# RWKV block on one core: the low-part subtractions of the k and v mixes go from VectorE to GpSimd

## The chip, the cores and the metric

The kernel runs on one core of a Trainium2 chip. Its engines are TensorE (PE, matmul), VectorE (DVE), ScalarE (ACT), GpSimd (POOL) and SyncE (SP, which issues the DMAs). They run on their own and wait for one another by semaphores. The metric is the device time of one launch in microseconds (us); less is better.

## The reference

The input is x with 8 batches of 1024 tokens and 512 channels. It is normalised and modulated, and the attention part mixes each token with the one before it, in three ways, for k, v and r:

```python
xx = jnp.pad(x, ((0, 0), (1, 0), (0, 0)))[:, :-1]
xk = x * time_mix_k + xx * (1.0 - time_mix_k)
xv = x * time_mix_v + xx * (1.0 - time_mix_v)
xr = x * time_mix_r + xx * (1.0 - time_mix_r)
k = jnp.einsum('btc,dc->btd', xk, Wk)
v = jnp.einsum('btc,dc->btd', xv, Wv)
sr = jax.nn.sigmoid(jnp.einsum('btc,dc->btd', xr, Wr))
w = -jnp.exp(time_decay)
rwkv = sr * _wkv(w, time_first, k, v)
return jnp.einsum('btc,dc->btd', rwkv, Wo)
```

`_wkv` is a recurrence over the tokens with a running maximum, a numerator and a denominator. Behind it a feed-forward part (normalise, 512 to 4096, gelu, back to 512) works on 2048 tokens.

## The kernel before, in words

**Two parts.** The attention part takes some 990 us, the feed-forward part the rest; the change touches the attention part alone. The order of every engine's instructions is written out by hand, and each instruction that depends on another engine waits on a semaphore's count.

**Steps.** The attention part works in 16 steps (`s`) of 512 tokens, two to a batch. A step's 512 channels are 4 chunks of 128 partitions; the recurrence takes them in two pairs, so there are 32 units (`u`), two to a step. A batch's code is written once with `h` = 0 and 1 for its two steps; the first and the last batch stand outside the loop. While VectorE works through the recurrence of step `s`, the same code makes ready the mixes of step `s + 1` (`ahead`) and finishes the residual of step `s - 1` (`behind`).

**The mixes.** ScalarE writes x times the mix factor into `whole` (`mixprods`, L345); VectorE adds the shifted part (`add_shifted`, L710, one instruction per chunk). `whole` has two halves: one for k, the other first for v and then for r.

**The split.** The projections for k and v are made of three matmuls each (L526 to L528): high by high, high by low, low by high. The high part `mix_hi` is a copy in a rounded type (ScalarE, `mix_leading`, L355); the low part `mix_lo` is `whole` minus `mix_hi` (`mix_rest`, L717). Each such instruction takes two chunks (128 partitions by 1024 elements), so a step has four: two for k, two for v. `mixhi_ready` releases each, and each counts `mixlo_ready` up by one.

**Who waits for `mix_lo`.** TensorE waits for both of k's before the k projection of the next step and for both of v's before the v projection (L516). ScalarE waits for k's two before it writes k's half of `whole` anew (L335), and for all four before it writes r's product over v's half (L341):

```python
if m == 2:
    act.wait_ge(mixlo_ready, s * 2 * SPLIT + 4)
```

**What stands around `mix_rest` on VectorE.** In the second unit of a step VectorE runs `denominator_states` (L748, two scans), `aggregate` (L677), `mix_rest` for k's first half, `weighted_values` (L754), `mix_rest` for k's second half, `numerator_states` (L760, two scans), four `add_shifted` for v (L710), two `residual` (L814, which read PSUM and SBUF), both `mix_rest` for v, `neg_mean_rstd` (L685, which waits for ScalarE's `rstd`, L310), and `outputs` (L768, L772). ScalarE makes `rstd` behind both copies of `mix_leading` for v.

GpSimd does nothing in the attention part but its first constants (L286 to L290); in the feed-forward part it clears `y` with four memsets (L1170).

Of the kernel before, what the change touches and what calls it, by code (L numbers as in the profile page):

```python
# [21 lines left out]
ALU = mybir.AluOpType  # L22
# [8 lines left out]
CT = C // P  # L31
ST = 512
TT_ = ST // P
STEPS = B * T // ST
# [7 lines left out]
SPLIT = 2  # L42
# [3 lines left out]
def attention(nc, io, per, scratch, out):  # L46
# [6 lines left out]
    with ExitStack() as ctx:  # L53
        def sb(name, shape, dt=F32):
            return ctx.enter_context(nc.sbuf_tensor(name, shape, dt))

        def sem(name):
            return ctx.enter_context(nc.semaphore(name))
# [11 lines left out]
        mix_hi = sb("mix_hi", [P, SPLIT, CT, ST], F32R)  # L70
        mix_lo = sb("mix_lo", [P, SPLIT, CT, ST], F32R)
        whole = sb("whole", [P, 2, CT, ST])
        mix = [whole[:, 0], whole[:, 1], whole[:, 1]]
# [87 lines left out]
        mixhi_ready = sem("mixhi_ready")  # L161
        mixlo_ready = sem("mixlo_ready")
# [121 lines left out]
        @block.gpsimd  # L284
        def _(pool):
            pool.memset(per["ident"][:], 0.0).then_inc(ident_zero, 1)  # L286
            pool.memset(per["eps"][:], EPS).then_inc(eps_ready, 1)

            pool.wait_ge(ident_zero, 1)
            pool.affine_select(out=per["ident"][:], in_=per["ident"][:], compare_op=ALU.not_equal, fill=1.0, base=0,  # L290
                               pattern=[[-1, P]], channel_multiplier=1).then_inc(ident_ready, 1)

        @block.scalar
        def _(act):
# [369 lines left out]
        def _(dve):  # L664
            def stats(s, h, x_count, ts, old):

                if old:

                    dve.wait_ge(lnv_ready, s)
                dve.wait_ge(x_loaded[h], x_count)  # L670
                for t in ts:
                    nc.vector.bn_stats(bn6[:, t], xin[:, h, t]).then_inc(bn_ready, 1)

            def aggregate():

                for t in range(TT_):
                    nc.vector.bn_aggr(mv[:, t], bn6[:, t]).then_inc(mv_ready, 1)  # L677
# [20 lines left out]
            def batch_mod(b, wait_free):  # L698
                if wait_free:
                    dve.wait_ge(hT_ready, b * 8)  # L700
                nc.vector.tensor_copy(mod[:], per["modT"][:, bass.ds(b, 1), 0:2, :].rearrange("p o q c -> p (o q) c")
                                      ).then_inc(mod_ready, 1)

            def add_shifted(s, m, cs):

                for c in cs:
                    if m == 0 and c == 0:
                        dve.wait_ge(shift_ready, s + 1)
                    dve.wait_ge(mixprod_ready, s * 12 + 4 * m + c + 1)
                    nc.vector.scalar_tensor_tensor(out=mix[m][:, c], in0=hT[:, c, 0:ST],  # L710
                                                   scalar=per["one_less_mix"][:, m, c:c + 1], in1=mix[m][:, c],
                                                   op0=ALU.mult, op1=ALU.add).then_inc(mixsum_ready, 1)

            def mix_rest(s, m, ks):
                for k in ks:
                    dve.wait_ge(mixhi_ready, s * 2 * SPLIT + 2 * m + k // 2 + 1)
                    nc.vector.tensor_tensor(mix_lo[:, m, k:k + 2], mix[m][:, k:k + 2], mix_hi[:, m, k:k + 2],  # L717
                                            ALU.subtract).then_inc(mixlo_ready, 1)

            def state_start(u, p, h):  # L720

                st = state[:, p]
                if h == 0:
                    nc.vector.memset(st[:, 0, :, 0], NEG_HUGE).then_inc(init_ready, 1)
                    nc.vector.memset(st[:, 1:3, :, 0], 0.0).then_inc(init_ready, 1)
                else:
                    nc.vector.tensor_copy(st[:, 0, :, 0], st[:, 0, :, ST]).then_inc(init_ready, 1)
                    nc.vector.tensor_copy(st[:, 1:3, :, 0], st[:, 1:3, :, ST]).then_inc(init_ready, 1)
# [22 lines left out]
            def weighted_values(u, q):  # L751
                dve.wait_ge(v_ready, u + 1)
                dve.wait_ge(den_state, u * 2 + 2)
                nc.vector.tensor_tensor(ha[:], ha[:], vb[:, q], ALU.mult).then_inc(e2v_ready, 1)  # L754
# [61 lines left out]
            def transposed_weights(m):  # L816
                if m < SPLIT:
                    for c in range(CT):
                        dve.wait_ge(wt_hi_ready, 4 * m + c + 1)
                        nc.vector.tensor_tensor(per["wT_lo"][:, m, c, :], proj[2][:, c % 2], per["wT_hi"][:, m, c, :],  # L820
                                                ALU.subtract).then_inc(wt_lo_ready, 1)
                else:
                    for c in range(1, CT, 2):
                        dve.wait_ge(wt_in_psum, 4 * m + c + 1)
                        nc.vector.tensor_copy(per["wT"][:, m - SPLIT, c, :], proj[2][:, 1]).then_inc(wt_odd, 1)
# [38 lines left out]
            dve.wait_ge(const_ready, 3)  # L864
            add_shifted(0, 0, range(CT))
            transposed_weights(2)
            mix_rest(0, 0, (0, 2))
            add_shifted(0, 1, range(CT))
            transposed_weights(3)
            mix_rest(0, 1, (0, 2))  # L870
            stats(1, 1, 16, range(TT_), True)
            dve.wait_ge(bn_ready, 8)
            add_shifted(0, 2, range(CT))
# [16 lines left out]
            def batch(b, first, last):  # L890
                for h in range(2):
                    s = b * 2 + h
                    u = b * 4 + 2 * h
                    ahead = not (last and h == 1)
                    behind = not (first and h == 0)
                    if ahead:
                        if h == 1:
                            batch_mod(b + 1, True)
                        shift(s + 1, 1 - h, False)
                    if not last:  # L900
                        stats(s + 2, h, b * 16 + 32, range(0, 3), True)
                    denominator_states(u, 0)
                    weighted_values(u, 0)
                    if not last:
                        stats(s + 2, h, b * 16 + 32, range(3, TT_), True)
                    numerator_states(u, 0)
                    outputs(u, 0, 0)
                    state_start(u + 1, 1, h)
                    denominator(u)
                    full_denominator(u, 0)  # L910
                    log_plus_m(u)
                    running_max(u + 1, 1)
                    if h == 1:
                        gate_projection(b)
                    if ahead:
                        add_shifted(s + 1, 0, range(0, 2))
                    output(u, 0, 0, h, s, not first)
                    if ahead:
                        add_shifted(s + 1, 0, range(2, 4))
                    if not last:  # L920

                        dve.wait_ge(bn_ready, s * 4 + 12)
                    denominator_states(u + 1, 1)
                    if not last:
                        aggregate()
                    if ahead:
                        mix_rest(s + 1, 0, (0,))
                    weighted_values(u + 1, 1)
                    if ahead:
                        mix_rest(s + 1, 0, (2,))  # L930
                    numerator_states(u + 1, 1)
                    if ahead:
                        add_shifted(s + 1, 1, range(CT))
                    if behind:
                        residual(s - 1, range(0, 2))
                    if ahead:
                        mix_rest(s + 1, 1, (0, 2))
                    if not last:
                        neg_mean_rstd(s + 2, True)
                    outputs(u + 1, 1, 1)  # L940
                    if ahead:
                        state_start(u + 2, 0, 1 - h)
                        add_shifted(s + 1, 2, range(0, 1))
                    denominator(u + 1)
                    if ahead:
                        add_shifted(s + 1, 2, range(1, 2))
                    full_denominator(u + 1, 1)
                    if ahead:
                        add_shifted(s + 1, 2, range(2, 4))
                    log_plus_m(u + 1)  # L950
                    if ahead:
                        running_max(u + 2, 0)
                    output(u + 1, 1, 1, h, s, not first)
                    if behind:
                        residual(s - 1, range(2, 4))
                    else:
                        gates()
# [443 lines left out]
```

## Time and profile before

| | us |
|---|---|
| median of 3 runs | 1727.7 (1726.23 to 1727.92) |
| the profiled execution's own time | 1727.92, its span 1727.9 |
| busy: TensorE, VectorE, ScalarE, GpSimd | 1606.3, 1180.7, 1001.4, 8.0 |
| VectorE busy in the 850 us from 100 to 950 | 831.17 |

In the profile an instruction's busy time runs from its start to its end. Instructions of VectorE overlap at their edges by some 0.1 us, so the distance from one start to the next is a little less than the duration. A TensorE matmul of 512 columns takes 0.39 us in the rows but starts every 0.23 us, so TensorE's busy share overstates it. An idle time in square brackets names the instruction whose end released the engine.

### The profile page before, as it was taken

Reading aid. Unit: us, or ns where it says so; the run is one execution under the profiler, and the core shown is the slowest. Engines: PE = TensorE matmul, PEld = TensorE weight load, DVE = VectorE, ACT = ScalarE, POOL = GpSimd, SP = SyncE. Lnnn points to the kernel's source line nnn. Section 1 sums busy time; section 2 is a strip of 40 time slices with the busy share of each in tenths; the row PEclk is TensorE's granted clock in tenths of the full one; section 3 lists DMA queues with packets and bytes.
Section 4 is the critical chain, followed back from the end, with each engine's and each line's share of the span. In section 5 each row is a group of like instructions: output and inputs, shape, how many; then the busy total and the mean of one; then the engine's idle time right before and its main releaser. Section 6 shows DMA issues by size and latency. Waiting matters only on the chain. (4 is left out here: it accounts for less than half of the span.)

```text
span 1727.9 us, 17469 instructions
## 1 busy us (share of the span) xinstructions
PE 1606.3 (93%) x6085; PEld 1119.3 (65%) x6085; DVE 1180.7 (68%) x1473; ACT 1001.4 (58%) x1379; POOL 8.0 (0%) x11
## 2 busy tenths in 40 slices
PE   5989999989999999999998769999999999999997
PEld 3645565555555555555555258888888888888886
DVE  4899999999999999999999464323232323232335
ACT  4787888888888888888886274222222222222221
POOL 0000000000000000000000010000000000000000
PEclk9999999999999999999999989999999999999999
DMA  7001211122012101221021230101010101010212
GB/s 268 25 7 49 79 73 31 49 73 79 24 49 79 73 30 49 73 79 49 0 104 49 93 127 25 49 0 50 1 49 0 50 1 49 0 49 0 86 49 98
DMA packets 48279, 93.63 MB, mean 54 GB/s; under 512 B 3893, under 2 KB 3913, under 8 KB 48225
## 3 DMA queue, kind: packets, MB, share of 16 engines
q1 hardware_dynamic: 48224, 92.88, 15.3%
q8 instruction: 37, 0.61, 0.1%
q14 instruction: 18, 0.14, 0.0%
HBM read 71.87 MB, written 21.00 MB: 54 GB/s over the span
## 5 line engine op out<-in xcount | busy, mean ns | idle before, releaser
L1095 ACT ACTIVATE h_raw<-up 128x512 f32<-128x512 f32 x128 | 76.5, 598 | 469.8 <-PE up L1187 469.1
L1256 DVE TENSOR_TENSOR h_lo<-h_raw,h_hi 128x512 fp32r<-128x512 f32 x128 | 88.4, 692 | 242.5 <-ACT h_hi L1100 242.5
L526 PE MATMUL proj<-mix_hi,wT_hi 128*128 128x512 f32 x512 | 217.4, 425 | 37.1 <-DVE mix_lo L717 37.1
L549 PE MATMUL misc<-wo_ga,yT 128*128 128x512 f32 x512 | 230.6, 604 | 19.0 <-DVE wo_ga L806 17.9
L1266 DVE TENSOR_TENSOR y<-down,y 128x512 f32<-128x512 f32 x128 | 88.3, 691 | 211.3 <-PE down L1205 211.3
L531 PE MATMUL proj<-whole,wT 128*128 128x512 f32 x512 | 227.8, 598 | 3.9 <-DVE whole L710 3.9
L527 PE MATMUL proj<-mix_lo,wT_hi 128*128 128x512 f32 x512 | 206.8, 404 | 0.0
L528 PE MATMUL proj<-mix_hi,wT_lo 128*128 128x512 f32 x512 | 206.7, 404 | 0.0
L1185 PE MATMUL up<-xT_hi,w_hi 128*128 128x512 f32 x512 | 200.4, 391 | 5.5 <-issue 3.9
L1203 PE MATMUL down<-w_hi,h_hi 128*128 128x512 f32 x512 | 199.3, 389 | 0.9 <-ACT h_raw L1127 0.9
L1187 PE MATMUL up<-xT_hi,w_lo 128*128 128x512 f32 x512 | 199.8, 390 | 0.0
L1186 PE MATMUL up<-xT_lo,w_hi 128*128 128x512 f32 x512 | 199.7, 390 | 0.0
L1205 PE MATMUL down<-w_hi,h_lo 128*128 128x512 f32 x512 | 199.2, 389 | 0.0
L1204 PE MATMUL down<-w_lo,h_hi 128*128 128x512 f32 x512 | 199.2, 389 | 0.0
L549 PEld LDWEIGHTS misc<-wo_ga,yT 128*128 128x128 f32 x512 | 97.6, 193 | 142.3 <-issue 129.4
L531 PEld LDWEIGHTS proj<-whole,wT 128*128 128x128 f32 x512 | 98.1, 192 | 116.0 <-issue 108.8
L526 PEld LDWEIGHTS proj<-mix_hi,wT_hi 128*128 128x128 f32 x512 | 99.2, 194 | 74.8 <-DVE mix_lo L717 27.9
L710 DVE SCALAR_TENSOR_TENSOR whole<-hT,one_less_mix,whole 128x512 f32<-128x512 f32 x192 | 134.9, 746 | 3.9 <-ACT whole L345 3.8
L345 ACT ACTIVATE whole<-hT,chan 128x512 f32<-128x512 f32 x192 | 124.0, 712 | 2.8 <-DVE mix_lo L717 2.8
L527 PEld LDWEIGHTS proj<-mix_lo,wT_hi 128*128 128x128 f32 x512 | 99.2, 194 | 25.1 <-issue 3.6
L528 PEld LDWEIGHTS proj<-mix_hi,wT_lo 128*128 128x128 f32 x512 | 98.8, 193 | 24.3
L1185 PEld LDWEIGHTS up<-xT_hi,w_hi 128*128 128x128 f32 x512 | 96.3, 188 | 27.2 <-issue 4.3
(125 smaller groups left out, 2421.8 us busy)
## 6 DMA issues: line engine op xcount, KB each, us to landing
xin<-in_x SPq DMA_DIRECT2D x16, 1024.0 KB, 5.3
xres<-in_x SPq DMA_DIRECT2D x16, 1024.0 KB, 7.3
ffn_wraw<-in_w SPq DMA_DIRECT2D x16, 1024.0 KB, 5.5
out<-xres SPq DMA_DIRECT2D x15, 1024.0 KB, 4.7
x<-out SPq DMA_DIRECT2D x4, 1024.0 KB, 7.8
out<-y SPq DMA_DIRECT2D x16, 256.0 KB, 2.0
y<-out SPq DMA_DIRECT2D x3, 1024.0 KB, 12.1
whole<-in_wmod SPq DMA_DIRECT2D x1, 2048.0 KB, 14.5
```

Of the source, the lines that this page charges most:

```text
L526: nc.tensor.matmul(proj[m][:, i], hi, mix_hi[:, m, c], start=(c == 0), stop=False)
L527: nc.tensor.matmul(proj[m][:, i], hi, mix_lo[:, m, c], start=False, stop=False)
L528: last = nc.tensor.matmul(proj[m][:, i], lo, mix_hi[:, m, c], start=False, stop=(c == CT - 1))
L531: last = nc.tensor.matmul(proj[m][:, i], per["wT"][:, m - SPLIT, c, d * P:(d + 1) * P], mix[m][:, c], start=(c == 0), stop=(c == CT - 1))
L549: last = nc.tensor.matmul(misc[:, t % 2], yT[:, h, c, t * P:(t + 1) * P], wo_ga[:, c], start=(c == 0), stop=(c == CT - 1))
L710: nc.vector.scalar_tensor_tensor(out=mix[m][:, c], in0=hT[:, c, 0:ST], scalar=per["one_less_mix"][:, m, c:c + 1], in1=mix[m][:, c], op0=AL ...
L1185: nc.tensor.matmul(up[:, f], hi, xT_hi[:, c, ts], start=(c == 0), stop=False)
L1186: nc.tensor.matmul(up[:, f], hi, xT_lo[:, c, ts], start=False, stop=False)
L1187: last = nc.tensor.matmul(up[:, f], lo, xT_hi[:, c, ts], start=False, stop=(c == CT - 1))
L1203: nc.tensor.matmul(down[:, t], hi, w2_hi[:, q, f], start=(f == 0), stop=False)
L1204: nc.tensor.matmul(down[:, t], hi, w2_lo[:, q, f], start=False, stop=False)
L1205: last = nc.tensor.matmul(down[:, t], lo, w2_hi[:, q, f], start=False, stop=(f == FT - 1))
```

## The change

The four subtractions of each step are issued by GpSimd, in a loop of its own over the steps, with the same operands, the same waits for `mixhi_ready` and the same counts of `mixlo_ready`. VectorE's calls of `mix_rest` go. No other engine's code is changed.

```diff
+            def mix_rest(s):
+                for m in range(SPLIT):
+                    for k in range(0, CT, 2):
+                        pool.wait_ge(mixhi_ready, s * 2 * SPLIT + 2 * m + k // 2 + 1)
+                        nc.gpsimd.tensor_tensor(mix_lo[:, m, k:k + 2], mix[m][:, k:k + 2], mix_hi[:, m, k:k + 2],
+                                                ALU.subtract).then_inc(mixlo_ready, 1)
+
+            mix_rest(0)
+            with pool.Fori(1, STEPS) as s:
+                mix_rest(s)
...
-            def mix_rest(s, m, ks):
-                for k in ks:
-                    dve.wait_ge(mixhi_ready, s * 2 * SPLIT + 2 * m + k // 2 + 1)
-                    nc.vector.tensor_tensor(mix_lo[:, m, k:k + 2], mix[m][:, k:k + 2], mix_hi[:, m, k:k + 2],
-                                            ALU.subtract).then_inc(mixlo_ready, 1)
...
-            mix_rest(0, 0, (0, 2))
...
-            mix_rest(0, 1, (0, 2))
...
-                    if ahead:
-                        mix_rest(s + 1, 0, (0,))
                     weighted_values(u + 1, 1)
-                    if ahead:
-                        mix_rest(s + 1, 0, (2,))
                     numerator_states(u + 1, 1)
                     if ahead:
                         add_shifted(s + 1, 1, range(CT))
                     if behind:
                         residual(s - 1, range(0, 2))
-                    if ahead:
-                        mix_rest(s + 1, 1, (0, 2))
```

VectorE before, in the second unit of a step; in brackets stands the semaphore that a row waits for:

```order
L748 SCALAR_TENSOR_TENSOR state<-state_bufs,state 128x512
L677 BN_AGGR mv<-bn 128x2 x4
L717 TENSOR_TENSOR mix_lo<-whole,mix_hi 128x1024 [waits mixhi_ready]
L754 TENSOR_TENSOR state_bufs<-state_bufs,vb 128x1024 [waits den_state,v_ready]
L717 TENSOR_TENSOR mix_lo<-whole,mix_hi 128x1024 [waits mixhi_ready]
L760 SCALAR_TENSOR_TENSOR state<-state_bufs,state 128x512 [waits e2v_ready]
L760 SCALAR_TENSOR_TENSOR state<-state_bufs,state 128x512
L710 SCALAR_TENSOR_TENSOR whole<-hT,one_less_mix,whole 128x512 [waits mixprod_ready] x4
L814 TENSOR_TENSOR xres<-misc,xres 128x512 [waits xres_loaded,o_in_psum] x2
L717 TENSOR_TENSOR mix_lo<-whole,mix_hi 128x1024 [waits mixhi_ready] x2
L685 SCALAR_TENSOR_TENSOR nmr<-mv,rstd 128x4 [waits rstd_ready,mv_ready,xn_ready]
L768 TENSOR_TENSOR vb<-out_weights,vb 128x1024 [waits ga_ready,e2v_ready]
```

VectorE at the same place of the changed kernel, whose line numbers are 11 higher down to the end of `add_shifted` in the file and 5 higher below it:

```order
L753 SCALAR_TENSOR_TENSOR state<-state_bufs,state 128x512
L688 BN_AGGR mv<-bn 128x2 x4
L759 TENSOR_TENSOR state_bufs<-state_bufs,vb 128x1024 [waits den_state,v_ready]
L765 SCALAR_TENSOR_TENSOR state<-state_bufs,state 128x512 [waits e2v_ready]
L765 SCALAR_TENSOR_TENSOR state<-state_bufs,state 128x512
L721 SCALAR_TENSOR_TENSOR whole<-hT,one_less_mix,whole 128x512 [waits mixprod_ready] x4
L819 TENSOR_TENSOR xres<-misc,xres 128x512 [waits xres_loaded,o_in_psum] x2
L696 SCALAR_TENSOR_TENSOR nmr<-mv,rstd 128x4 [waits rstd_ready,mv_ready,xn_ready]
L773 TENSOR_TENSOR vb<-out_weights,vb 128x1024 [waits ga_ready,e2v_ready]
```

The four rows of `mix_lo` are gone from VectorE and nothing else has moved there. GpSimd of the changed kernel, behind its constants, to the loop's end (REGISTER_ALU and the branch count the loop and the semaphores); before, nothing stood there:

```order
L297 TENSOR_TENSOR mix_lo<-whole,mix_hi 128x1024 [waits mixhi_ready] x4
L301 UNCONDITIONAL_BRANCH
L301 ISA
L297 TENSOR_TENSOR mix_lo<-whole,mix_hi 128x1024 [waits mixhi_ready]
L296 REGISTER_ALU
L297 TENSOR_TENSOR mix_lo<-whole,mix_hi 128x1024 [waits mixhi_ready]
L296 REGISTER_ALU
L297 TENSOR_TENSOR mix_lo<-whole,mix_hi 128x1024 [waits mixhi_ready]
L296 REGISTER_ALU
L297 TENSOR_TENSOR mix_lo<-whole,mix_hi 128x1024 [waits mixhi_ready]
L301 REGISTER_ALU
L301 COMPARE_AND_BRANCH
```

Four stand ahead of the loop (step 0), and four run in each of the 15 turns.

## Rows read from the trace of the kernel before

**Rows 1.** The page: its first line.
```profile
span 1727.9 us, 17469 instructions
```

**Rows 2.** Busy time of each engine in stretches (us from the start).
```profile
core 0: us, PE busy (x) PEld busy (x) DVE busy (x) ACT busy (x) POOL busy (x), PEclk, DMA share, GB/s
100.00:950.00 850.00, 783.74 (x2573) 473.01 (x2573) 831.17 (x967) 706.38 (x934) 0.00 (x0) 0.98 0.16 56
...
409.00:524.00 115.00, 106.64 (x351) 64.88 (x350) 113.04 (x135) 96.87 (x129) 0.00 (x0) 0.97 0.16 57
```

**Rows 3.** Groups of instructions: busy us, mean ns.
```profile
L717 DVE TENSOR_TENSOR mix_lo<-whole,mix_hi 128x1024 fp32r<-128x1024 f32 x64 | 76.3, 1213 | 0.0
```

**Rows 4.** Timeline of VectorE: start us, us.
```profile
434.65 2.46 DVE L748 TENSOR_TENSOR_SCAN state<-state_bufs,state 128x512 f32<-128x512 f32 x2 [0.79 <-ACT state_bufs L393]
437.03 0.35 DVE L677 BATCH_NORM_AGGREGATE mv<-bn 128x2 f32<-128x6 f32 x4
437.30 1.19 DVE L717 TENSOR_TENSOR mix_lo<-whole,mix_hi 128x1024 fp32r<-128x1024 f32 x1
438.41 1.22 DVE L754 TENSOR_TENSOR state_bufs<-state_bufs,vb 128x1024 f32<-128x1024 f32 x1
439.54 1.22 DVE L717 TENSOR_TENSOR mix_lo<-whole,mix_hi 128x1024 fp32r<-128x1024 f32 x1
440.68 2.45 DVE L760 TENSOR_TENSOR_SCAN state<-state_bufs,state 128x512 f32<-128x512 f32 x2
443.05 2.72 DVE L710 SCALAR_TENSOR_TENSOR whole<-hT,one_less_mix,whole 128x512 f32<-128x512 f32 x4
445.68 1.29 DVE L814 TENSOR_TENSOR xres<-misc,xres 128x512 f32<-128x512 f32 x2
446.88 2.36 DVE L717 TENSOR_TENSOR mix_lo<-whole,mix_hi 128x1024 fp32r<-128x1024 f32 x2
449.14 0.16 DVE L685 SCALAR_TENSOR_TENSOR nmr<-mv,rstd 128x4 f32<-128x4 f32 x1
449.22 1.23 DVE L768 TENSOR_TENSOR vb<-out_weights,vb 128x1024 f32<-128x1024 f32 x1
...
452.69 0.76 DVE L710 SCALAR_TENSOR_TENSOR whole<-hT,one_less_mix,whole 128x512 f32<-128x512 f32 x1
```

**Rows 5.** Timeline of ScalarE in the same stretch.
```profile
434.47 1.99 ACT L355 ACTIVATE mix_hi<-whole 128x1024 fp32r<-128x1024 f32 x2
...
444.48 1.06 ACT L355 ACTIVATE mix_hi<-whole 128x1024 fp32r<-128x1024 f32 x1 [0.32 <-DVE whole L710]
445.80 1.06 ACT L355 ACTIVATE mix_hi<-whole 128x1024 fp32r<-128x1024 f32 x1 [0.27 <-DVE whole L710]
446.77 0.28 ACT L308 ACTIVATE lnv<-mv,eps 128x4 f32<-128x4 f32 x1
447.08 0.20 ACT L310 ACTIVATE rstd<-lnv 128x4 f32<-128x4 f32 x1
```

**Rows 6.** Timeline of TensorE: k's first matmul of the next step.
```profile
440.89 0.49 PE L526 MATMUL proj<-mix_hi,wT_hi 128*128 128x512 f32 x1 [2.80 <-DVE mix_lo L717]
```

**Rows 7.** Timeline of GpSimd, whole span.
```profile
0.74 0.20 POOL L286 MEMSET ident<- 128x128 f32 x1 [0.29 <-POOLq L1387]
...
1.17 0.29 POOL L290 TENSOR_SCALAR_AFFINE_SELECT ident<-ident 128x128 f32<-128x128 f32 x1 [0.19 <-POOL ident L286]
1004.89 1.81 POOL L1170 MEMSET y<- 128x2048 f32 x1 [1003.42 <-PE down L1217]
1017.75 1.81 POOL L1170 MEMSET y<- 128x2048 f32 x1 [11.05 <-PE down L1217]
```

**Rows 8.** Timeline of VectorE beside these two memsets.
```profile
1005.85 0.69 DVE L1294 TENSOR_TENSOR xT_lo<-h_raw,xT_hi 128x512 fp32r<-128x512 f32 x1 [0.64 <-ACT xT_hi L1131]
...
1018.93 0.91 DVE L1287 TENSOR_SCALAR y<-y,ffn_rstd,ffn_nmr 128x512 f32<-128x512 f32 x1
```

**Rows 9.** All instructions of line 1287: count, min/median/max ns.
```profile
L1287 DVE TENSOR_SCALAR y<-y,ffn_rstd,ffn_nmr x8: 529/540/912, 1018.9 to 1026.9; 128x512 f32<-128x512 f32 x8
```

## The prediction, made before the changed kernel ran

> **What bounds the kernel now.** The page and the windows come first. The span is 1727.9 us [rows 1]; the profiled execution's own time is 1727.92, 0.2 above the median of 1727.7, so sums made against the span need no correction. In the 850 us from 100 to 950, which is the attention part without its ends, VectorE is busy 831 us and TensorE 784 by its rows, which overlap, so that this overstates it, ScalarE 706, GpSimd 0 [rows 2]. The reader is to see that in this part one engine is full: two steps take 115 us, of which VectorE works 113 [rows 2]. What VectorE sheds or takes on in a step is therefore what the step's length follows, until another engine's order stops it. The feed-forward part is not touched.
>
> Next I read VectorE's own row of instructions at the place of the change [rows 4]. From 434.65 to 450 it waits once, 0.79 us ahead of the scans; behind them one instruction follows another. The four subtractions stand at 437.30, 439.54 and 446.88 (two), and from each start to the next instruction's start they take 438.41 - 437.30 = 1.11, 440.68 - 439.54 = 1.14 and 449.14 - 446.88 = 2.26: 4.51 us in a step. The group has 64 of 1213 ns [rows 3].
>
> **What the change removes.** Sixty of the 64 stand in the 15 passes that make the mixes of steps 1 to 15, the other four in the start. VectorE sheds 15 x 4.51 = 68 us. That would be the gain if the same work cost nothing on GpSimd, if VectorE could use the time, and if the two engines did not disturb each other. None of the three holds.
>
> **What GpSimd takes for one.** GpSimd runs no instruction with two inputs before. Its rows [rows 7]: a memset of 128 elements per partition 0.20 us, of 2048 elements 1.81; so a written element costs (1.81 - 0.20)/1920 = 0.84 ns and the rest is about 0.1 us. The affine select reads and writes the same 128 elements in 0.29, so reading adds (0.29 - 0.20)/128 = 0.70 ns. A subtraction of 1024 elements writes once and reads twice. The lower bound, with all reading hidden under the writing, is 0.1 + 1024 x 0.84 = 0.96 us; the upper, with every pass at the writing pace, 0.1 + 3 x 1024 x 0.84 = 2.68. I take the sum of the parts, 0.1 + 1024 x (0.84 + 2 x 0.70) = 2.4 us, since the affine select shows that reading is not hidden. Four of them are 9.6 us in a step, which GpSimd, empty in a step of 57, has room for.
>
> The Trainium skill, GPSIMD Engine Reference, section 3 (Performance versus the Vector engine), gives 4497 ns for an addition of two inputs over 2048 elements on GpSimd and 2293 on VectorE. Half of the latter is 1.15, and the row here has 1.21 [rows 3]; half of the former would be 2.25 us, an estimate from that page, and the sum below would come to 1773 by it.
>
> **What is late next if the engines do not disturb each other.** For k the high parts are copied from 434.47, one per us [rows 5], so GpSimd would start at about 435.5 and end its two at 437.9 and 440.3. TensorE's first k matmul starts now at 440.89, behind the second subtraction [rows 6]: it would start 0.5 us earlier. VectorE would reach v's `add_shifted` 2.25 us earlier, and ScalarE would no longer wait the 0.32 and 0.27 ahead of v's copies, so its `rstd`, which now ends at 447.28, would end at 446.7 [rows 5]. But VectorE, with all 4.51 us shed, reaches `neg_mean_rstd` at 449.14 - 4.51 = 444.6, and stands there until 446.7. So of 4.51 us only 2.4 are left at this instruction. Behind it r's product waits for all four low parts: v's copies would end at 445.2 and 446.2, GpSimd's two at 447.6 and 450.0, ScalarE's first product at about 450.8, while the `add_shifted` for r that needs it comes at 452.69 now [rows 4]. That is 1.9 us a step, and it is the most that this order lets through: 15 x 1.9 = 28 us.
>
> **Whether they disturb each other** is the term that decides, and the trace of before has no case of two such instructions side by side. Its bounds: nothing, or VectorE standing still for the whole of each GpSimd instruction. Two rows are the nearest [rows 8]. A subtraction of VectorE at 1005.85 lies wholly inside GpSimd's memset of 1004.89 to 1006.70 and takes its usual 0.69. An instruction with one input and two per-partition scalars at 1018.93 meets the memset of 1017.75 to 1019.56 and takes 912 ns, where the median of its eight is 540 [rows 9]: it ends at 1019.84, 0.28 behind the memset. So there is something that both engines need, and the one that comes second can be held to the end of the other's instruction. The memset reads nothing; the moved subtraction reads two operands at once with VectorE's instructions, nearly all of which here read two from SBUF. Of the two rows I go by the one that was held, since it is the one whose engines wanted the same thing, and take the whole of each GpSimd instruction as lost to VectorE.
>
> The Trainium skill, SBUF — State Buffer, section Who interferes with whom, says that a VectorE instruction with two SBUF inputs conflicts with a GpSimd instruction that reads SBUF and not with one that only writes, and that the later one is blocked for the whole instruction. Both rows of this trace agree (0.69 unharmed beside a memset, 912 ns for an instruction of another kind); no row here shows the case of the rule itself. By it the share lost is one, as I take it, and against it stands only the rival of free running.
>
> **The sum.** What hides a GpSimd instruction is VectorE work that doesn't take two SBUF inputs. At this place that is `aggregate` (0.35) and the two `residual`, which read one operand from PSUM (1.2 from start to start) [rows 4]: 1.55 us. All else between 434.65 and 449.22 takes two. Placed by hand: GpSimd's first comes in at the scans' joint, 435.9 to 438.3, the second scan follows, the second GpSimd instruction runs from 439.6 to 442.0 with `aggregate` beside it, then `weighted_values`; v's `add_shifted` end at 448.1, the third runs from there with the residuals beside it, the fourth behind `neg_mean_rstd`, and `outputs` starts at about 453 instead of 449.22. Per step 4 x 2.4 - 1.55 - 4.51 = 3.5 us, times 15 is 53 us. TensorE's k then starts at 442.1, 1.2 later, and the step is 3.5 longer, so TensorE does not become the bound; ScalarE's product for r starts at 453.6, ahead of the `add_shifted` at 456. In the start, step 0's four are followed by r's product as well; VectorE waits there already and I put it at 1 us, between 0 and 4 x (2.4 - 1.2) = 5. Together 1727.9 + 53 + 1 = 1782. With 2.68 us an instruction the sum is 15 x (10.72 - 6.06) + 1 = 71, or 1799; with 0.96 it would be a gain, which the order above limits to 28. The point from which it decides is (4.51 + 1.55)/4 = 1.5 us an instruction.
>
> **The rivals.**
> 1. Free running: VectorE isn't slowed, and the gain is the 28 us above, 1700. For it speaks the unharmed subtraction at 1005.85; against it, that the memset reads nothing. It decides if VectorE loses less than 4.51 of the 9.6 - 1.55 = 8.05 exposed us, a share of 0.56. A GpSimd instruction under 1.5 us has the same sign.
> 2. A partial loss, each engine slowing the other without holding it. At a share of a half, VectorE loses 4.0 and sheds 4.5, near no change: 1710 to 1745 for shares from 0.4 to 0.7.
> 3. GpSimd starves: VectorE's instructions overlap at their edges [rows 4], so one might keep the other engine out until VectorE waits or runs an instruction with fewer inputs. Then GpSimd's first instruction begins at `aggregate`, 437.1, the second at the residuals, and k's matmuls start near 448 instead of 440.89 [rows 6]; v's two come behind `outputs`, and the last at about 456.5, so that `add_shifted` for r starts at 457.3 instead of 452.69: 4.6 us a step on VectorE and up to 7 on TensorE, 15 x 4.6 to 15 x 7 = 69 to 105, 1797 to 1833.
>
> **How the numbers follow.** Holding for the whole instruction 0.63 (of it 0.02 with an instruction short enough to gain), starving 0.10, partial 0.12 (a third each way), free running 0.15. A difference of 0.2%, 3.5 us, is about what a measurement of this kernel can tell from no change. Faster: 0.15 + 0.04 + 0.02 = 0.21. Same: 0.04. Slower: 0.75. The forecast is 1782; its own range, with instructions of 2.0 to 2.7 us, is 1757 to 1800. The range over the cases reaches from 1722, which leaves out free running and most of the partial gains, to 1815, which takes in half of starving.
>
> **What would show each step right or wrong.** GpSimd's rows: 64 subtractions, their duration against 2.4. VectorE's instructions with two inputs beside them: stretched to GpSimd's ends (holding), unharmed (free), or stretched in part. The residuals beside a GpSimd instruction should keep their 1.29 us for two. A step pair should take about 122 us instead of 115. A wait of VectorE at `neg_mean_rstd` for `rstd` of about 2 us would show free running; GpSimd's rows long, or late behind their releaser, with TensorE waiting at k for more than 5 us, would show starving. The forecast is wrong if GpSimd's duration is under 1.5 us or the exposed share under 0.56.

## The result, and the profile after

The changed kernel takes 1771.2 us (median of 4 runs, 1770.81 to 1773.19) against 1727.81 before: +43.4 us, a ratio of 1.0252 with a 95% interval of 1.0237 to 1.0266. It is slower. The forecast was 1782 in a range of 1722 to 1815.

The page after: the span, VectorE's and GpSimd's share, then the new group of GpSimd and the group of the scans it meets (columns: busy us, mean ns, idle us before).

```profile
span 1769.2 us, 17512 instructions
PE 1621.0 (92%) x6085; PEld 1128.3 (64%) x6085; DVE 1215.8 (69%) x1409; ACT 1003.1 (57%) x1379; POOL 192.8 (11%) x75
...
L297 POOL TENSOR_TENSOR mix_lo<-whole,mix_hi 128x1024 fp32r<-128x1024 f32 x64 | 184.8, 2908 | 762.5 <-ACT mix_hi L366 762.5
...
L753 DVE TENSOR_TENSOR_SCAN state<-state_bufs,state 128x512 f32<-128x512 f32 x64 | 124.3, 1983 | 18.2 <-ACT state_bufs L404 18.2
```

VectorE lost the 76.3 us of its 64 subtractions [rows 3], and yet its busy time rose from 1180.7 to 1215.8. So its other instructions became longer. Which, the timeline of VectorE after shows, at the place that answers to [rows 4] (start us, us):

```profile
449.50 4.52 DVE L753 TENSOR_TENSOR_SCAN state<-state_bufs,state 128x512 f32<-128x512 f32 x2 [0.79 <-ACT state_bufs L404]
453.94 0.35 DVE L688 BATCH_NORM_AGGREGATE mv<-bn 128x2 f32<-128x6 f32 x4
454.21 3.03 DVE L759 TENSOR_TENSOR state_bufs<-state_bufs,vb 128x1024 f32<-128x1024 f32 x1
457.28 2.46 DVE L765 TENSOR_TENSOR_SCAN state<-state_bufs,state 128x512 f32<-128x512 f32 x2
459.65 2.71 DVE L721 SCALAR_TENSOR_TENSOR whole<-hT,one_less_mix,whole 128x512 f32<-128x512 f32 x4
462.28 1.28 DVE L819 TENSOR_TENSOR xres<-misc,xres 128x512 f32<-128x512 f32 x2
463.92 0.74 DVE L696 SCALAR_TENSOR_TENSOR nmr<-mv,rstd 128x4 f32<-128x4 f32 x1 [0.35 <-ACT rstd L321]
464.58 1.21 DVE L773 TENSOR_TENSOR vb<-out_weights,vb 128x1024 f32<-128x1024 f32 x1
465.72 4.44 DVE L777 TENSOR_TENSOR state_bufs<-out_weights,state 128x2048 f32<-128x2048 f32 x1
...
470.22 0.74 DVE L721 SCALAR_TENSOR_TENSOR whole<-hT,one_less_mix,whole 128x512 f32<-128x512 f32 x1
```

And GpSimd's four subtractions at the same place:

```profile
450.44 2.50 POOL L297 TENSOR_TENSOR mix_lo<-whole,mix_hi 128x1024 fp32r<-128x1024 f32 x1 [41.61 <-ACT mix_hi L366]
...
452.90 3.26 POOL L297 TENSOR_TENSOR mix_lo<-whole,mix_hi 128x1024 fp32r<-128x1024 f32 x1
...
462.21 2.42 POOL L297 TENSOR_TENSOR mix_lo<-whole,mix_hi 128x1024 fp32r<-128x1024 f32 x1 [6.05 <-ACT mix_hi L366]
...
464.60 3.41 POOL L297 TENSOR_TENSOR mix_lo<-whole,mix_hi 128x1024 fp32r<-128x1024 f32 x1
```

Read the two together. GpSimd's first runs from 450.44 to 452.94, in the middle of two scans that took 2.46 and now take 4.52. GpSimd's second is issued at 452.90 and ends at 456.16: it waits in its turn until the scans end at 454.02, and then runs 2.14 us. `weighted_values`, issued at 454.21, takes 3.03 in place of 1.22 and ends 1.08 behind GpSimd. The third lies beside the two residuals, which keep their 1.28, and holds only `nmr`, 0.74 in place of 0.16, until its end. The fourth lets the first instruction of `outputs` pass, and the second takes 4.44 in place of 2.29. In these rows the engines take turns, one instruction each, and no such pair runs together. Held in this step: 2.06 + 1.81 + 0.58 + 2.15 = 6.60 us.

From the scans to r's first `add_shifted` it is now 470.22 - 449.50 = 20.72 us, and was 452.69 - 434.65 = 18.04 [rows 4]: 2.68 more. VectorE shed 4.51, so 7.19 came in: 6.60 of holding, 0.35 of waiting for `rstd`, and 0.24 where two instructions no longer overlap at their edges.

A batch's other step is held at another place. There GpSimd's first is issued ahead of the scans, so that both scans are held and `weighted_values` is not; first the changed kernel, then the kernel before:

```profile
389.52 2.89 POOL L297 TENSOR_TENSOR mix_lo<-whole,mix_hi 128x1024 fp32r<-128x1024 f32 x1 [41.83 <-ACT mix_hi L366]
...
392.37 3.27 POOL L297 TENSOR_TENSOR mix_lo<-whole,mix_hi 128x1024 fp32r<-128x1024 f32 x1
...
390.11 6.61 DVE L753 TENSOR_TENSOR_SCAN state<-state_bufs,state 128x512 f32<-128x512 f32 x2
...
396.91 1.19 DVE L759 TENSOR_TENSOR state_bufs<-state_bufs,vb 128x1024 f32<-128x1024 f32 x1
...
410.92 0.74 DVE L721 SCALAR_TENSOR_TENSOR whole<-hT,one_less_mix,whole 128x512 f32<-128x512 f32 x1
```
```profile
378.15 2.44 DVE L748 TENSOR_TENSOR_SCAN state<-state_bufs,state 128x512 f32<-128x512 f32 x2
...
396.07 0.74 DVE L710 SCALAR_TENSOR_TENSOR whole<-hT,one_less_mix,whole 128x512 f32<-128x512 f32 x1
```

The scans lose 4.17 us here; with 0.54 at `nmr` and 2.17 at the second instruction of `outputs` 6.88 us are held. The stretch takes 20.81 us, 17.92 before: 2.89 more.

From one copy of `mod` to the next (two steps) it is 120.32 us, 114.77 before: 5.55 more, as 2.68 + 2.89 say. That is 2.78 us a step, times 15 is 42.

TensorE's first k matmul waits 3.35 us for GpSimd, where it waited 2.80 for VectorE [rows 6]; in the batch's other step it waits 1.92. VectorE's own waits for TensorE at the residuals are 5.8 us in the whole run, 5.9 before, so it is not TensorE that makes the step longer. The row of the 3.35:

```profile
456.29 0.79 PE L537 MATMUL proj<-mix_hi,wT_hi 128*128 128x512 f32 x1 [3.35 <-POOL mix_lo L297]
```

### The profile page after: what moved, and what is told of

It reads as the page before. It is cut to its first block and busy times, and to the rows that moved or that the text cites. A ratio compares the mean times of both kernels' runs of the same rounds, so it can differ in the third digit from the quotient of the medians.

```text
span 1769.2 us, 17512 instructions
## 1 busy us (share of the span) xinstructions
PE 1621.0 (92%) x6085; PEld 1128.3 (64%) x6085; DVE 1215.8 (69%) x1409; ACT 1003.1 (57%) x1379; POOL 192.8 (11%) x75
## 5 line engine op out<-in xcount | busy, mean ns | idle before, releaser
L297 POOL TENSOR_TENSOR mix_lo<-whole,mix_hi 128x1024 fp32r<-128x1024 f32 x64 | 184.8, 2908 | 762.5 <-ACT mix_hi L366 762.5
L560 PE MATMUL misc<-wo_ga,yT 128*128 128x512 f32 x512 | 234.6, 613 | 29.3 <-DVE wo_ga L811 17.6
L537 PE MATMUL proj<-mix_hi,wT_hi 128*128 128x512 f32 x512 | 222.1, 434 | 40.7 <-POOL mix_lo L297 40.6
L753 DVE TENSOR_TENSOR_SCAN state<-state_bufs,state 128x512 f32<-128x512 f32 x64 | 124.3, 1983 | 18.2 <-ACT state_bufs L404 18.2
```

Source lines behind the costliest of these rows:

```text
L297: nc.gpsimd.tensor_tensor(mix_lo[:, m, k:k + 2], mix[m][:, k:k + 2], mix_hi[:, m, k:k + 2], ALU.subtract).then_inc(mixlo_ready, 1)
L537: nc.tensor.matmul(proj[m][:, i], hi, mix_hi[:, m, c], start=(c == 0), stop=False)
L560: last = nc.tensor.matmul(misc[:, t % 2], yT[:, h, c, t * P:(t + 1) * P], wo_ga[:, c], start=(c == 0), stop=(c == CT - 1))
```

## The experiments

Two theories stand against each other, with a third between them. **Holding**: an instruction of VectorE with two inputs from SBUF and a GpSimd instruction that reads SBUF do not run at once. **Lateness**: the low parts are ready later, and TensorE and ScalarE wait for them. **Sharing**: both engines slow each other in proportion. All ratios are to the kernel before.

**One half at a time.** In k_only GpSimd has k's two subtractions and VectorE keeps v's, with a semaphore for each; v_only is the reverse.

```diff
+                    nc.gpsimd.tensor_tensor(mix_lo[:, 0, k:k + 2], mix[0][:, k:k + 2], mix_hi[:, 0, k:k + 2],
+                                            ALU.subtract).then_inc(mixlo_side, 1)
...
-                        mix_rest(s + 1, 0, (0,))
...
-                        mix_rest(s + 1, 0, (2,))
```

> Only k's two subtractions of each step run on GpSimd; v's two stay on VectorE. Holding (a two-input VectorE instruction stands still while a GpSimd subtraction runs): the changed kernel's rows show about 2.1 and 1.8 us held beside k's two, against 2.25 shed, so +1.6 us a step, 15 steps: +25 us, about 1752. Lateness alone (the cost is that TensorE and ScalarE get the low parts later; VectorE is not held): all of TensorE's wait for low parts stands at k, so the whole loss of 43 us would be here, about 1771, with VectorE's rows at their usual lengths. Sharing (both engines slow in proportion): k's scans and weighted_values stretched by less than the GpSimd instruction's length, about 1740.

> Only v's two subtractions of each step run on GpSimd; k's two stay on VectorE. Holding: 0.6 us held at neg_mean_rstd and 2.15 at the second instruction of outputs, some 0.4 us of waiting for rstd, against 2.26 shed: +0.9 us a step, +13 us, about 1741; k_only and v_only together should give the whole loss of 43. Lateness alone: TensorE does not wait for v's low parts, so no loss, 1728 or less. Sharing: about 1730.

k_only took 1757.62 us, a ratio of 1.0172 (1.0155 to 1.0189), v_only 1742.66, 1.0084 (1.0067 to 1.0101). The two losses, 29.3 and 14.4, add up to 43.7, the change's 43.4. Lateness falls: it wanted all of it at k and none at v. The groups show that each half stretches its own neighbours alone; in k_only, the scans and the second instruction of `outputs`:

```profile
L760 DVE TENSOR_TENSOR_SCAN state<-state_bufs,state 128x512 f32<-128x512 f32 x64 | 124.2, 1982 | 18.1 <-ACT state_bufs L405 18.1
...
L784 DVE TENSOR_TENSOR state_bufs<-out_weights,state 128x2048 f32<-128x2048 f32 x32 | 73.1, 2285 | 0.0
```

and the same two in v_only:

```profile
L784 DVE TENSOR_TENSOR state_bufs<-out_weights,state 128x2048 f32<-128x2048 f32 x32 | 105.5, 3297 | 0.0
...
L760 DVE TENSOR_TENSOR_SCAN state<-state_bufs,state 128x512 f32<-128x512 f32 x64 | 78.7, 1271 | 18.2 <-ACT state_bufs L405 18.2
```

**The removal without the reading.** GpSimd clears the low parts instead of subtracting, so the low part of the mixes is left out of the product; its loop over the steps is written out.

```diff
-                        nc.gpsimd.tensor_tensor(mix_lo[:, m, k:k + 2], mix[m][:, k:k + 2], mix_hi[:, m, k:k + 2],
-                                                ALU.subtract).then_inc(mixlo_ready, 1)
+                        pool.memset(mix_lo[:, m, k:k + 2].bitcast(F32), 0.0).then_inc(mixlo_ready, 1)
```

> GpSimd sets the low parts to zero by a memset (0.96 us each by the rows) in place of the subtraction, so that the low part of the mixes is left out of the product; VectorE's four subtractions are gone as in the change. It measures what the removal is worth when GpSimd reads nothing. Holding by readers alone: no two-input VectorE instruction is stretched; the gain is what the order lets through, 1.9 to 2.4 us a step: 28 to 36 us, 1692 to 1700, with VectorE waiting about 2 us at neg_mean_rstd. Holding by any GpSimd instruction: scans and weighted_values stretched by 0.7 to 0.9 us beside the memsets, and a gain under 20 us.

1697.23 us, 0.9818 (0.9802 to 0.9835): -31.1. A memset is shorter than a subtraction (951 ns), so the price alone does not decide; the scans do, which keep 1271 ns though memsets lie beside them. VectorE's timeline shows what the order keeps of the 4.51 us a step: waits at `nmr` for `rstd` and at r's `add_shifted` for ScalarE's product.

```profile
475.80 2.46 DVE L751 TENSOR_TENSOR_SCAN state<-state_bufs,state 128x512 f32<-128x512 f32 x2
...
487.04 0.16 DVE L694 SCALAR_TENSOR_TENSOR nmr<-mv,rstd 128x4 f32<-128x4 f32 x1 [1.08 <-ACT rstd L319]
...
491.48 0.75 DVE L719 SCALAR_TENSOR_TENSOR whole<-hT,one_less_mix,whole 128x512 f32<-128x512 f32 x1 [0.90 <-ACT whole L354]
```

The same move thus has two prices: -31 where GpSimd only writes, +43 where it reads.

**The reading without the removal.** Three kernels keep VectorE's subtractions and add to GpSimd work on a buffer that nobody reads (512 elements, released by `mixhi_ready` in steps 1 to 15): subtractions of two constant inputs, copies of one, and pairs of memsets.

```diff
+                    nc.gpsimd.tensor_tensor(side[:], per["wT"][:, 0, 0], per["wT"][:, 0, 1], ALU.subtract).then_inc(mixlo_side, 1)
...
+                    nc.gpsimd.tensor_copy(side[:], per["wT"][:, 0, 0]).then_inc(mixlo_side, 1)
...
+                    pool.memset(side[:], 0.0).then_inc(mixlo_side, 1)
```

> The kernel before, with four added GpSimd subtractions in each of steps 1 to 15, of 512 elements, over weights that never change and into a buffer that nobody reads, released by the same semaphore as the low parts. No instruction of another engine waits for them. Holding: 4 x 1.15 us less the residuals' 1.2 and aggregate's 0.35 is about 3 us a step, +45 us, about 1773, and stretched VectorE rows. Lateness alone: no cost, 1728. Sharing: about half of holding, 1750.

> The kernel before, with four added GpSimd copies of 512 elements in each of steps 1 to 15, one input each, into a buffer that nobody reads. If one read is enough to hold: each copy of some 0.6 us holds VectorE for most of its length, 4 x 0.6 less the cover is about 1 us a step, +10 to +25 us, with stretched scans. If only two inputs at a time hold, or if the engines share, no loss, 1728.

> The kernel before, with eight added GpSimd memsets of 512 elements in each of steps 1 to 15, two behind each high part, into a buffer that nobody reads; together they keep GpSimd about as long as the side subtractions of 1.1 us. Only instructions that read hold VectorE: no loss, 1728 within 4 us, VectorE's scans and nmr at their usual lengths. Any GpSimd instruction holds: as side_sub, +45 us.

side_sub took 1772.82 us, 1.0255 (1.0237 to 1.0272); side_copy 1742.34, 1.0086 (1.007 to 1.0101); side_memset 1730.46, 1.0007 (0.9998 to 1.0017). No engine waits for any of this work, so +44.5 us is holding alone. Three groups of VectorE make up 43.9 of it: these scans 100.4 us for 78.7, the subtractions 84.4 for 76.3, `nmr` 16.6 for 2.5. In side_copy one input of GpSimd's is enough. The scans and `nmr` of one step in each, first side_sub, then side_copy:

```profile
451.93 3.43 DVE L759 TENSOR_TENSOR_SCAN state<-state_bufs,state 128x512 f32<-128x512 f32 x2 [0.79 <-ACT state_bufs L404]
...
468.17 1.25 DVE L696 SCALAR_TENSOR_TENSOR nmr<-mv,rstd 128x4 f32<-128x4 f32 x1
```
```profile
380.08 3.11 DVE L759 TENSOR_TENSOR_SCAN state<-state_bufs,state 128x512 f32<-128x512 f32 x2
...
395.23 0.58 DVE L696 SCALAR_TENSOR_TENSOR nmr<-mv,rstd 128x4 f32<-128x4 f32 x1
```

In side_memset eight memsets a step, 63.0 us of GpSimd in all, leave the scans at 1270 ns and `nmr` at 156; side_sub's 60 subtractions, at 1.30 us where nothing is in the way, are 78 us of work. Sharing falls with these rows: `nmr`, 0.16 us long, grows to 1.25 and ends at 469.42, with GpSimd's subtraction (466.08 + 3.32 = 469.40).

That subtraction also shows that the two engines do not always take turns. It was issued at 466.08, and yet VectorE's next subtraction, issued at 467.04, went ahead of it. In the last step of side_sub a subtraction issued at 948.48 is passed by three that VectorE issues at 949.38, 950.51 and 951.65:

```profile
948.48 6.59 POOL L299 TENSOR_TENSOR side<-wT 128x512 f32<-128x512 f32 x1
```
```profile
948.25 2.35 DVE L728 TENSOR_TENSOR mix_lo<-whole,mix_hi 128x1024 fp32r<-128x1024 f32 x2
950.51 1.21 DVE L779 TENSOR_TENSOR vb<-out_weights,vb 128x1024 f32<-128x1024 f32 x1
951.65 2.28 DVE L783 TENSOR_TENSOR state_bufs<-out_weights,state 128x2048 f32<-128x2048 f32 x1
953.85 1.24 DVE L738 COPY state<-state 128x2 f32<-128x2 f32 x1
```

VectorE's four instructions keep their lengths, and GpSimd's 1.30 us of work come only beside the small copy, which is held until GpSimd ends at 955.07. Which engine goes next when both wait is not settled by these runs.

**Versions meant to gain.** If holding is the rule, GpSimd is free where VectorE reads one operand. chunk_beside gives it only chunk 0 of v's subtraction, whose time is beside the two residuals:

```diff
+                nc.gpsimd.tensor_tensor(mix_lo[:, 1, 0:1], mix[1][:, 0:1], mix_hi[:, 1, 0:1], ALU.subtract
+                                        ).then_inc(mixlo_side, 1)
...
-                        mix_rest(s + 1, 1, (0, 2))
+                        mix_rest(s + 1, 1, (0, 2), 1)
```

> A version meant to gain: the kernel before, with one quarter of v's subtraction (chunk 0, 512 elements) on GpSimd in steps 1 to 15, where VectorE runs the two residuals next, which read only one operand from SBUF. Holding: GpSimd's 1.1 us lie beside the residuals' 1.2 and cost VectorE nothing or 0.1; VectorE sheds 0.55 us a step: -6 to -8 us, 1720 to 1722. If the residuals are held as well, no gain or a loss of up to 8.

1720.61 us, 0.9959 (0.9946 to 0.9973). GpSimd's 1.32 us start at 441.99, and on VectorE the residuals keep their 1.28; what is left of v's subtraction is 1.81 for 2.36 [rows 4]:

```profile
442.07 1.28 DVE L825 TENSOR_TENSOR xres<-misc,xres 128x512 f32<-128x512 f32 x2
443.26 1.81 DVE L728 TENSOR_TENSOR mix_lo<-whole,mix_hi 128x512 fp32r<-128x512 f32 x2
```

output_beside leaves the subtractions with VectorE and gives GpSimd the product that ends each second unit, beside the residuals and the statistics.

```diff
+                nc.gpsimd.tensor_tensor(yT[:, h, 2:4], vb[:, 1], ga[:], ALU.mult).then_inc(y_ready, 1)
...
-                        stats(s + 2, h, b * 16 + 32, range(0, 3), True)
+                        stats(s + 2, h, b * 16 + 32, range(0, 4), True)
...
-                    output(u + 1, 1, 1, h, s, not first)
```

> A version meant to gain by the same rule with another instruction: the kernel before, with the product that ends each step's second unit (yT, two inputs, 1024 elements) on GpSimd, started when kp of the next unit is ready, so that it lies beside the residuals and the statistics, which read one operand; the fourth statistics instruction is put with the other three, and aggregate follows the next scans, so that VectorE has work there. Holding: VectorE sheds 1.13 us a step, of which the wait for ScalarE's state weights takes back 0.5: -0.6 us a step, about -10 us, 1718. If statistics or residuals are held by GpSimd: a loss of 1 to 2 us a step, +15 to +30.

1725.62 us, 0.9984 (0.9975 to 0.9993): a quarter of the forecast. Between the residuals and the statistics stands the small copy, 0.16 us before, and it is held until GpSimd's 404.76 + 2.37 = 407.13. It reads one operand, from SBUF, and for a copy that is not enough:

```profile
405.57 1.59 DVE L711 COPY hT<-hT 128x4 f32<-128x4 f32 x1
407.08 2.46 DVE L687 BATCH_NORM_STATS2 bn<-xin 128x6 f32<-128x512 f32 x4
```

copies_late puts the copies (`batch_mod`, `shift`) behind the statistics, and both_beside joins it with chunk_beside.

```diff
-                    if ahead:
-                        if h == 1:
-                            batch_mod(b + 1, True)
-                        shift(s + 1, 1 - h, False)
                     if not last:
                         stats(s + 2, h, b * 16 + 32, range(0, 4), True)
+                    if ahead:
+                        if h == 1:
+                            batch_mod(b + 1, True)
+                        shift(s + 1, 1 - h, False)
```

> output_beside, with the small copies (mod, or the token before the block in hT; 0.16 us, one input, SBUF to SBUF) put behind the four statistics instructions instead of ahead of them. In output_beside this copy stood 1.59 us beside GpSimd's product. If GpSimd holds copies of this kind as well, the copy is back at 0.16, VectorE waits for ScalarE's state weights instead from some 4.5 us behind kp, and the gain over the kernel before is about 0.85 us a step: -13 us, 1715. If the copy was late for another reason (its semaphore waits), nothing changes against output_beside, 1726.

> chunk_beside and copies_late in one kernel. If both hide GpSimd beside one-operand work and neither takes the other's place, their gains add: -8 and -13, about 1707. If the wait for rstd or for ScalarE's product eats the second, about 1715.

copies_late took 1717.95 us, 0.9937 (0.9925 to 0.995). The copy is back at 0.15, and VectorE waits 0.88 for ScalarE's state weights, 0.34 in such a step before. That takes back about half of the product's 1.13; whether it is why the run is at -10.4 and not at the -13 expected was not tested, and neither was what VectorE's new order (statistics, `aggregate`, copies) is worth by itself:

```profile
403.20 2.46 DVE L687 BATCH_NORM_STATS2 bn<-xin 128x6 f32<-128x512 f32 x4
405.58 0.15 DVE L711 COPY hT<-hT 128x4 f32<-128x4 f32 x1
406.62 2.46 DVE L763 TENSOR_TENSOR_SCAN state<-state_bufs,state 128x512 f32<-128x512 f32 x2 [0.88 <-ACT state_bufs L408]
```

both_beside took 1709.93 us, 0.9893 (0.9876 to 0.991): -18.4, about the sum of -7.7 and -10.4, against an expected 1707. It beats both kernels.

## Why the prediction was right, and where its sizes were off

- **VectorE is the bound, and sheds 4.51 us a step.** Right. Where nothing is held, what the order lets through was put at 1.9 us a step or 28 us; memset_in_place measured 31.1, with the two waits that were named, for `rstd` and for r's product; its memsets end earlier than the subtractions of 2.4 us for which the 28 was worked out.
- **Holding for the whole of each GpSimd instruction.** Right, and shown by the held rows and by side_sub against side_memset, which give GpSimd a like amount of work and differ in whether it reads. The row that the prediction went by, 912 ns beside a memset, was no such case: memsets hold neither the scans nor `nmr`. That it led to the right share was in part luck. The Trainium skill (SBUF — State Buffer, Who interferes with whom) has VectorE instructions with two SBUF inputs conflict with GpSimd instructions that read SBUF, not with those that only write; by that rule side_memset should be free and side_copy should not, and the runs agree (1.0007 and 1.0086). That the later instruction is the blocked one, as the prediction also took from there, does not always hold: side_sub's subtraction was issued first and passed three times.
- **A GpSimd subtraction of 2.4 us.** Near: where nothing is in its way it takes 2.34 (the least of 64) to 2.37 (the product of the same size in output_beside). The Trainium skill (GPSIMD Engine Reference, section 3) led to an estimate of 2.25, and 1773 by it was the nearer sum, by luck: the time of one instruction is nearer to 2.4, and the smaller figure offset the error of the next point.
- **The sum, 3.5 us a step.** Mis-sized: 2.78. The term that failed is the exposed time, put at 9.6 - 1.55 = 8.05: the holding measures 6.60 in one step and 6.88 in the other, and with the wait and the edges 7.19 and 7.40 came in. A held instruction loses less than GpSimd's 2.4: 2.06 and 1.81 beside k's two, 2.15 beside v's second. GpSimd's work had begun when the held one was issued, and the held one ends less than its own length behind it (`weighted_values` 1.08 of 1.22). v's first holds 0.58 instead of 1.2, because the wait for `rstd` lies beside it as well as the residuals; that wait, which I did not count, costs 0.35 itself. In all 43.4 us in place of 54.
- **The order by hand.** Wrong in its places, not in its kind: it put v's second ahead of `outputs`, and it ran between the two instructions of `outputs`; in one step of each batch `aggregate` and `weighted_values` meet no subtraction at all.
- **Cover by instructions with one SBUF operand.** Right for the residuals and `aggregate`; wrong where it was used again: in output_beside I counted on the copy, which was held.
- **The rivals.** Free running needs GpSimd not to read; sharing is ruled out by `nmr`, which grows to several times its length and ends with GpSimd's. Starving did not happen in the changed kernel: its subtractions took at most 3.42 us, and TensorE waited 3.35 and 1.92 at k, not the more than 5 that starving would show. The mechanism exists all the same: in side_sub and side_copy single instructions of GpSimd were passed until they had taken 6.59 and 6.13 us.

## What to carry to other kernels

A move from VectorE to GpSimd is priced by what VectorE runs beside it, not by GpSimd's idle time: beside instructions with two SBUF inputs, the moved instruction cost VectorE 1.8 to 2.2 of its 2.4 us here, and a small SBUF copy was held as well. Look for the stretches where VectorE reads one operand from PSUM, or runs statistics, and cut the moved piece to that length; here 1.3 us beside two residuals and 2.4 beside residuals and statistics, with a new order of VectorE's, gained 18.4 us where the whole move lost 43.4. Then check what VectorE does with the time, as an order by hand may turn it into a wait.

## What the runs showed of the hardware that was not expected

- An instruction of GpSimd that waits for VectorE counts as busy: the same work shows 2.34 to 3.42 us in the changed kernel, so GpSimd's 184.8 busy us hold some waiting.
- The order of issue does not settle who goes first. In the two steps shown of the changed kernel at most one waiting instruction passed at a time; in side_sub a GpSimd subtraction issued at 948.48 was passed by three issued later and took 6.59 us for 1.30.
- Length does not protect: `nmr`, 4 elements and 0.16 us, took up to 1.25 beside GpSimd, and a copy of 4 elements with one input 1.59.
- GpSimd's copies of one input, 0.61 us at the least, hold VectorE too, at +14.0 us for 60 of them.
